# Quantised attention: chains of tiles accumulated in PSUM, with the bank multiplied in place by the ratio of two scales between tiles

**Trace summary.** One profiled execution on the slowest core, in us unless ns is written; L12 is line 12 of the kernel. 1 busy time (PEld: TensorE's weight loads), 2 busy tenths in 40 slices (PEclk: granted clock), 3 DMA queues, 4 the chain that ended last, 5 costly groups with the idle time before them and its releaser, 6 DMA issues. The chain is left out here.

```text
span 485.8 us, 11373 instructions; the slowest of 8 cores (477.3 to 485.8 us)
## 1 busy us (share of the span) xinstructions
PE 398.6 (82%) x3969; PEld 349.0 (72%) x3969; DVE 394.4 (81%) x961; ACT 321.9 (66%) x997; POOL 302.6 (62%) x257
## 2 busy tenths in 40 slices
PE   3839796769699499996598898998899899969786
PEld 2828776757487488886588787897788785958465
DVE  2787618468966978899999999998878895869995
ACT  1526632537574248986579889889888994666562
POOL 0453002467832229989899888787789898546652
PEclk9968799779989789998799999999999995889899
DMA  6999950146777079999999999999999999991001
GB/s 180 333 335 314 327 191 1 43 134 216 223 247 256 12 230 332 330 332 338 314 338 336 329 319 327 346 316 315 324 331 329 340 321 326 332 354 52 0 0 45
DMA packets 37724, 122.26 MB, mean 252 GB/s; under 512 B 7442, under 2 KB 7954, under 8 KB 37412
## 3 DMA queue, kind: packets, MB, share of 16 engines
q1 hardware_dynamic: 34434, 120.45, 75.3%
q10 hardware_dynamic: 3234, 1.09, 1.0%
HBM read 120.99 MB, written 0.52 MB: 250 GB/s over the span
## 5 line engine op out<-in xcount | busy, mean ns | idle before, releaser
L234 POOL TENSOR_TENSOR WL<-ring,WH 128x512 fp32r<-128x512 f32 x54 | 77.7, 1456 | 61.5 <-ACT WH L225 61.5
L1680 PE MATMUL g_bank<-g_low_XH,ring 128*128 128x128 f16 x768 | 96.0, 225 | 15.5 <-DVE g_low_acc L1412 13.3
L1412 DVE SCALAR_TENSOR_TENSOR g_low_acc<-g_bank,g_low_ST,g_low_acc 128x128 f32<-128x128 f32 x380 | 101.6, 340 | 4.4 <-PE g_bank L1681 3.2
L1681 PE MATMUL g_bank<-g_low_XL,ring 128*128 128x128 f16 x768 | 96.0, 225 | 0.0
L1680 PEld LDWEIGHTS g_bank<-g_low_XH,ring 128*128 128x128 fp8e4 x768 | 77.0, 101 | 20.7 <-issue 16.6
L225 ACT ACTIVATE WH<-ring 128x512 fp32r<-128x512 f32 x116 | 67.3, 626 | 20.5 <-PE f_bank L251 12.6
L1681 PEld LDWEIGHTS g_bank<-g_low_XL,ring 128*128 128x128 fp8e4 x768 | 77.5, 101 | 1.4 <-issue 1.3
L234 DVE TENSOR_TENSOR WL<-ring,WH 128x512 fp32r<-128x512 f32 x62 | 63.8, 1069 | 16.2 <-ACT WH L225 16.1
L1363 POOL TENSOR_TENSOR g_low_acc<-g_low_acc,g_z 128x512 f32<-128x512 f32 (+1 forms) x54 | 67.7, 1254 | 9.4 <-ACT g_z L1572 3.4
L1412 DVE SCALAR_TENSOR_TENSOR g_acc_o<-g_bank,g_low_STO,g_acc_o 128x128 f32<-128x128 f32 x248 | 66.8, 343 | 4.0 <-PE g_bank L1681 3.9
L1680 PE MATMUL g_bank<-g_CH,ring 128*128 128x128 f16 x512 | 64.2, 226 | 4.9 <-ACT g_z L1572 3.5
(11 more groups left out here) (335 smaller groups left out, 853.2 us busy)
## 6 DMA issues: line engine op xcount, KB each, us to landing
ring<-in_g_stream SPq DMA_DIRECT2D x160, 512.0 KB, 11.2
ring<-in_m_stream SPq DMA_DIRECT2D x26, 512.0 KB, 19.2
ring<-in_f_stream SPq DMA_DIRECT2D x24, 512.0 KB, 18.5
ring<-in_a_stream SPq DMA_DIRECT2D x8, 512.0 KB, 15.3
residual<-in_x SPq DMA_DIRECT2D x4, 256.0 KB, 6.0
early<-in_a_read SPq DMA_DIRECT2D x1, 1024.0 KB, 12.6
early<-in_m_read SPq DMA_DIRECT2D x1, 1024.0 KB, 4.8
early<-in_g_scale_rows SPq DMA_DIRECT2D x1, 768.0 KB, 6.8
```

The costliest lines, as they stand in the source:

```text
L234: eng.tensor_tensor(self.WL[n % PART_SLOTS][:, :], self.tile(name, t), f32(self.WH[n % PART_SLOTS][:, :]), ALU.subtract).then_inc(self.lo_ ...
L1412: dve.scalar_tensor_tensor(out=dst, in0=src, scalar=scale, in1=dst, op0=ALU.mult, op1=ALU.add)\
L1680: pe.matmul(y, codes[:, c], high, start=True, stop=False)
L1681: mm = pe.matmul(y, codes[:, c], low, start=False, stop=True)
```

**Timings so far.**

| | before |
|---|---|
| device time, median of 3 (lowest to highest) | 490.48 us (487.59 to 496.88) |
| profiled execution, its own time / its span | 487.67 us / 485.8 us |
| span of the cores in it | 477.3 to 485.8 us |
| busy over the span: TensorE / VectorE / ScalarE / GpSimd | 398.6 / 394.4 / 321.9 / 302.6 us |
| read from HBM in the span | 120.99 MB, 250 GB/s |

**Reference program.**

```python
# H = 2048, NH, NKV, HD = 32, 8, 128, GS = 128, ZERO = 8.0
def _dequant_matmul(x, qw, scales):
    w = (qw.astype(jnp.float32) - ZERO) * jnp.repeat(scales, GS, axis=0)
    return x @ w
q = _dequant_matmul(hidden_states, qw_q, scales_q).reshape(b, s, NH, HD).transpose(0, 2, 1, 3)
k = _dequant_matmul(hidden_states, qw_k, scales_k).reshape(b, s, NKV, HD).transpose(0, 2, 1, 3)
v = _dequant_matmul(hidden_states, qw_v, scales_v).reshape(b, s, NKV, HD).transpose(0, 2, 1, 3)
...
q = _apply_rope(q, cos, sin)
k = _apply_rope(k, cos, sin)
...
scores = jnp.einsum('bhqd,bhkd->bhqk', q, k) / math.sqrt(HD)
scores = jnp.where(causal[None, None], scores, jnp.finfo(scores.dtype).min)
attn = jax.nn.softmax(scores.astype(jnp.float32), axis=-1).astype(q.dtype)
ctx = jnp.einsum('bhqk,bhkd->bhqd', attn, v)
ctx = ctx.transpose(0, 2, 1, 3).reshape(b, s, NH * HD)
return _dequant_matmul(ctx, qw_o, scales_o)
```

**Change tried.** Output columns are now made by 16 chains: 12 for v, k and q (16 tiles each), four for the output projection (32 tiles each). A chain keeps one PSUM bank from its first tile to its last; only the first product has `start`. After tile k the whole bank is multiplied in place by scale(k)/scale(k+1), and after the last tile by that tile's scale, so all earlier tiles end with the right factor. The multiply of one tile is one VectorE instruction of 128x512 or four ScalarE instructions of 128x128; which engine takes which tile is settled when the program is built. The accumulators, the `z` buffers and GpSimd's additions are gone. Six banks hold chains, and a static order (`tile_order`) interleaves up to six open chains, if it can with three other tiles between two of one chain. The order of the stream in DRAM follows it. The term of the zero point is added by a small product into the chain's own bank, and rope reads the bank. The ratios of v, k and q are computed in nine small steps on ScalarE, VectorE and GpSimd in the MLP stage, those of the output projection in the attention.

```diff
--- before.py
+++ after.py
+COLS = D // NT
+
+CHAINS = [(m, i) for m, i in SETS if m != "o"] + [("o", n) for n in range(COLS)]
+QKV_CHAINS = len(CHAINS) - COLS
+CHAIN_BANKS = 6
+SETTLE = {"v": 4, "k": 12, "q": 9}
+BEGIN, APART = 10, 18
+SCORES, MAX, EXP, INVERT, NORMALISE, TURN, COPY, VALUES, HIGH, LOW, SUM, SUM_ADD = 0, 0, 5, 7, 10, 14, 16, 20, 23, 26, 33, 35
+CONTEXT = LOW + 2
+SHARES = (6, 6, 4, 4, 2, 2)
...
+def length(chain):
+    return NH if chain[0] == "o" else KD
+
+
+def bank_of(n):
+    return n % CHAIN_BANKS if n < QKV_CHAINS else n - QKV_CHAINS
+
+
+def tile_order():
+
+
+    order, done, credit, used = [], [0] * len(CHAINS), [0] * len(CHAINS), [-99] * len(CHAINS)
+    last, begins = {}, []
+
+    def open_(n, t):
+        if done[n] == length(CHAINS[n]):
+            return False
+        m, _ = CHAINS[n]
+        if done[n] == 0:
+            before = [x for x in range(n) if bank_of(x) == bank_of(n)]
+            if any(x not in last or t < last[x] + SETTLE[CHAINS[x][0]] for x in before):
+                return False
+        if m == "o":
+            i = done[n] // REP
+            return i < len(begins) and t >= begins[i] + CONTEXT
+        return True
+
+    while len(order) < G_TILES:
+        t = len(order)
+        ready = [n for n in range(len(CHAINS)) if open_(n, t)]
+        for at, n in enumerate(ready[:len(SHARES)]):
+            credit[n] += SHARES[at]
+        for gap in (4, 3, 2, 1):
+            found = [n for n in ready[:len(SHARES)] if t - used[n] >= gap]
+            if found:
+                break
+        n = max(found, key=lambda n: (credit[n], -n))
+        order.append((n, done[n]))
+        done[n] += 1
+        credit[n] -= sum(SHARES)
+        used[n] = t
+        if done[n] == length(CHAINS[n]):
+            last[n] = t
+            if CHAINS[n][0] == "q":
+                begins.append(max(t + BEGIN, begins[-1] + APART if begins else 0))
+    return order, last, begins
+
+
+ORDER, LAST_TILE, BEGINS = tile_order()
...
+class Ratios:
...
+    STEPS = 9
...
+    def scalar(self, eng):
+        self.begin(eng, 0)
+        eng.activation(self.size, self.scales, ACT.Abs).then_inc(self.done, 1)
+
+    def vector(self, eng, n):
+        self.begin(eng, n)
+        top = self.least[:, 0, :, :]
+        if n == 1:
+            step = eng.tensor_reduce(top, self.size, AXX, ALU.max)
+        elif n == 2:
+            step = eng.tensor_scalar(top, top, 2.0 ** -70, 2.0 ** -100, ALU.mult, ALU.max)
+        elif n == 4:
+            step = eng.tensor_tensor(self.ratios, self.size, self.every(0), ALU.is_lt)
+        else:
+            step = eng.reciprocal(self.size, self.ratios)
+        step.then_inc(self.done, 1)
+
+    def pool(self, eng, n):
+        self.begin(eng, n)
+        if n == 3:
+            step = eng.tensor_scalar(self.least[:, 1, :, :], self.least[:, 0, :, :], 2.0, None, ALU.mult)
+        elif n == 5:
+            step = eng.tensor_tensor(self.ratios, self.ratios, self.every(1), ALU.mult)
+        elif n == 6:
+            step = eng.tensor_tensor(self.ratios, self.ratios, self.scales, ALU.add)
+        else:
+            part = self.ratios[:, :, :, 0:self.count - 1]
+            step = eng.tensor_tensor(part, part, self.size[:, :, :, 1:], ALU.mult)
+        step.then_inc(self.done, 1)
+
...
+    RATIO_AT = {14: 0, 16: 1, 17: 2, 18: 3, 20: 4, 22: 5, 24: 6, 26: 7, 28: 8}
...
+        work = {True: 0, False: 0}
+        asked = {}
+        for i, at in enumerate(BEGINS):
+            for step, vector, amount in ((MAX, True, 120), (EXP, False, 220), (INVERT, True, 20), (NORMALISE, False, 120), (COPY, False, 60),
+                                         (HIGH, False, 60), (LOW, True, 70), (SUM_ADD, True, 30)):
+                asked.setdefault(at + step, []).append((vector, amount))
+        for (m, _), slot in LAST_OF.items():
+            if m in "qk":
+                asked.setdefault(slot + ROTATE, []).append((True, 140 if m == "q" else 200))
+        by_vector, count, scaled_count = [], {True: 0, False: 0}, []
+        for slot in range(G_TILES):
+            for vector, amount in asked.get(slot, ()):
+                work[vector] = max(work[vector], PACE * slot) + amount
+            ends = {vector: max(work[vector], PACE * slot) + (68 if vector else 113) for vector in (True, False)}
+            vector = ends[True] <= ends[False]
+            work[vector] = ends[vector]
+            by_vector.append(vector)
+            count[vector] += 1
+            scaled_count.append(count[vector])
...
-            def pair(n, k, p):
...
-                pool.tensor_tensor(dst, dst, src, ALU.add).then_inc(z_added, 1)
...
-            def merge(n):
...
+            def tile(t, n, k):
+                pass
...
-            def pair(n, k0, p):
...
-                        dve.scalar_tensor_tensor(out=dst, in0=src, scalar=scale, in1=dst, op0=ALU.mult, op1=ALU.add)\
-                           .then_inc(summed, 1)
+            def tile(t, n, k):
+                if not by_vector[t]:
+                    return
+                dve.wait_ge(st.codes_used, t + 1)
+                if n >= QKV_CHAINS and k == 0:
+                    dve.wait_ge(ratios.done, Ratios.STEPS)
+                if n < QKV_CHAINS:
+                    scales = MS[:, n, k, :]
+                else:
+                    scales = MO[:, n - QKV_CHAINS, :, k]
+                dst = target(n, k)
+                dve.tensor_tensor(blocks4(bank(n)[:, :]) if dst is None else dst[:, :, :], blocks4(bank(n)[:, :]),
+                                  scales.unsqueeze(2).broadcast_to([P, 4, P]), ALU.mult).then_inc(scaled[True], 1)
...
-            def pair(n, k0, p):
...
-                        last = act.activation(dst, bank[:, (2 * e + j) * P:(2 * e + j + 1) * P], ACT.Copy, scale=scale)
-                last.then_inc(z_done, 1)
+            def load_router():
+
+                act.wait_ge(zero_done, len(ended))
+                act.dma_start(env["early"][:, :, 0:AR], t["f_router"]).then_inc(env["router_loaded"], 16)
+
+            def tile(t, n, k):
+                if by_vector[t]:
+                    return
+                act.wait_ge(st.codes_used, t + 1)
+                if n >= QKV_CHAINS and k == 0:
+                    act.wait_ge(ratios.done, Ratios.STEPS)
+                dst = target(n, k)
+                for j in range(4):
+                    src = bank(n)[:, j * P:(j + 1) * P]
+                    scale = MS[:, n, k, j:j + 1] if n < QKV_CHAINS else MO[:, n - QKV_CHAINS, j, k:k + 1]
+                    last = act.activation(src if dst is None else dst[:, j, :], src, ACT.Copy, scale=scale)
+                last.then_inc(scaled[False], 1)
...
+            def zero(chain):
...
-                    c = at // 4 * NT + j * P
-                    mm = pe.matmul(scalar_bank(turn_of_zero[n])[:, j * P:(j + 1) * P], SN[strip, c // P, :], XS[strip, :],
-                                   start=True, stop=True)
+                    c = n // 4 * NT + j * P
+                    mm = pe.matmul(bank(n)[:, j * P:(j + 1) * P], SN[strip, c // P, :], XS[strip, :], start=False,
+                                   stop=j == 3, skip_group_check=True)
                 mm.then_inc(zero_done, 1)
...
-            def pair(n, k0, p):
...
-                            pe.matmul(y, codes[:, c], high, start=True, stop=False)
-                            mm = pe.matmul(y, codes[:, c], low, start=False, stop=True)
-                    mm.then_inc(*((y_dve, 1), (st.codes_used, 2))[half])
+            def tile(t, n, k):
+                chain = CHAINS[n]
+                if t % GROUP == 0:
+                    st.wait_loaded(pe, "g", t)
+                if k:
+                    wait_scaled(pe, chain, k - 1)
+                else:
+                    for before in [x for x in range(n) if bank_of(x) == bank_of(n)][-1:]:
+                        wait_settled(pe, CHAINS[before])
+                if chain[0] == "o":
+                    if k % REP == 0:
+                        pe.wait_ge(ctx_low, k // REP + 1)
+                    high, low = CH[k // REP][:, k % REP, :], CL[k // REP][:, k % REP, :]
+                else:
+                    if n == 0 and k % 4 == 0:
+                        pe.wait_ge(x_low, k // 4 + 1)
+                    elif n < 4 and k == 0:
+                        pe.wait_ge(x_low, 4)
+                    high, low = XH[:, k, :], XL[:, k, :]
+                codes = st.codes(t)
+                for j in range(4):
+                    c = slice(j * P, (j + 1) * P)
+                    pe.matmul(bank(n)[:, c], codes[:, c], high, start=k == 0 and j == 0, stop=False, skip_group_check=True)
+                    mm = pe.matmul(bank(n)[:, c], codes[:, c], low, start=False, stop=j == 3, skip_group_check=True)
+                mm.then_inc(st.codes_used, 1)
...
-            def zero_o(n):
+            def turn_output(n):
 
                 strip = slice(32 * n, 32 * n + NH)
+                wait_scaled(pe, ("o", n), NH - 1)
```

(120 more changed lines are left out.)

254 lines of the change are left out of this document (59 added, 195 removed).

**Forecast.** VectorE's multiply-adds were taken to bound the attention, with TensorE the limit afterwards. 28 us of idle time, less 14 for waits, 2 for ratios and 2 at the end, gave 10 us off 490.5: 480 us, range 469 to 491.

**Effect.** New time over old: 1.0232, so slower.

The changed kernel took 499.25 us (median; 497.6 to 502.3) against 490.62 us before (487.59 to 496.88): a ratio of 1.0232, 95% interval 1.0169 to 1.0294. It is slower, by about 9 us; whether by more than 2% the interval leaves open. In some executions the cores of one die ran at a lower clock and the time was longer: the ratios, and from here on all medians and ranges, leave these out (the 496.88 us above is one).

What follows compares the result with a forecast made beforehand.

Steps and rivals of the forecast that it cites:

- That the multiplies would be cheap: Quantised attention: one multiply does a whole tile in about 0.68 us on VectorE, or four blocks in 1.14 us on ScalarE.
- That VectorE set the attention's pace, so that its relief would let TensorE run through: Quantised attention: VectorE, busy 218.16 of 240 us, sets the pace; afterwards TensorE keeps its 212 us and becomes the limit.
- 2 us for the ratio steps: MLP stage: computing the ratios there, on engines that the stage needs, costs 2 us.
- That 28 us of idle time could go and half would be given back to round trips: Quantised attention: 28 us of TensorE's idle time could go; 14 us given back as products wait for multiplies queued behind softmax.
- That the delivery allows the attention to end about 20 us earlier: Attention's end: the other 136 code groups need 217 us at 329 GB/s, so it can't end before about 397 us.
- That the routed layer keeps its pace: Routed layer behind the attention: it keeps its pace after the change.
- The strongest counter-case: Attention: TensorE waits out round trips at most of 128 output tiles, 0.16 us more each, 20 us in all; slower 0.09.

**Why the prediction was wrong.**

The prediction was 480 us, 2% faster; measured were 499.25 us against 490.62, a ratio of 1.0232. **The main cause is the nine small steps that compute the ratios of v, k and q in the MLP stage: they lengthened it from 79.9 to 92.4 us.** Without them the changed kernel took 489.05 us, and the kernel before with only them added took 501.24 us. A second term was wrong by about as much: the attention was to become 12 us shorter (28 us of TensorE's idle time, less 14 for waits and 2 at the end) and became 0.7 us shorter. With that alone the kernel would have stayed level with the one before, as it does without the steps; the steps make it slower.

- *That the multiplies would be cheap* was right. 0.68 us for a tile on VectorE and 0.286 us for a block on ScalarE were forecast, 0.69 and 0.28 were measured; about two tiles of three went to VectorE.
- *That VectorE set the attention's pace, so that its relief would let TensorE run through* did not come out. Between like points of the stage VectorE's busy time fell from 218 to 170 us of 240 and TensorE's idle time stayed at 27 to 28 us. A full engine next to one busy for 88% isn't proof of a queue behind it: TensorE's wait for VectorE's work on the banks, 13.3 us on core 4, was as long afterwards. The change put new waits into the chains at the same time, so what VectorE's load cost before isn't read from this.
- *2 us for the ratio steps* is the step that failed and turned the sign. They were priced as if they were short work for engines with room. Core 4 shows four steps on VectorE of 1.56, 0.18, 1.49 and 4.94 us, 8.2 us together, and four on GpSimd of 0.35, 2.19, 3.55 and 2.90 us, 9.0 together. VectorE's 29 weight splits in the stage went from 31.5 to 36.2 us beside them. 8.2 + 4.7 = 12.9 us is close to the 12.7 us that core 4's MLP stage grew by (80.5 to 93.2). In that stage TensorE waits for VectorE's results in order (4.8 us before, 10.9 us after, for `m_unit` alone), so this work had no slack to hide in. With the reciprocal alone left out, 4.94 us long, the stage took 87.4 us instead of 92.4.
- TensorE's granted clock in the second half of that stage fell on core 4 from a mean of 0.94 to 0.83: it ran a larger part of the stretch at 1.2 instead of 2.4 GHz. It stood at the lower level from 131.5 to 138.3 us, from within a wait of 4.46 us on, and from 145.2 to 155.3 us, from 0.7 us behind a wait of 2.2 us through one of 4.64 us. The 150 matmuls were busy 28.4 instead of 24.7 us. With the steps taken out it was 0.94 again, so it is a consequence. It hardly cost anything of its own: cores 0 and 1 had a mean of 0.73 there and were busy 31.4 and 31.3 us, yet this half took 42.1 and 41.9 us on them and 41.2 to 43.0 us on the others.
- *That 28 us of idle time could go and half would be given back to round trips* was wrong in its size and reason. Up to VectorE's last instruction the attention became 2.4 us shorter (257.4 to 255.0). With all multiplies but a chain's last left out it was 246.1, 11 us less than on the same chip with them (256.9), and TensorE then waited 22.5 us for codes on core 4, so what the multiplies and their waits cost by themselves isn't read from it. The ratio steps for the output projection, in the same stage, had no price in the prediction. Once the transfers were issued later they were worth 5.2 us (257.4 to 252.1); one reciprocal of 3.35 us stands among them. Even then the attention was 6.3 us shorter than before, not 12.
- *That the delivery allows the attention to end about 20 us earlier* was wrong. The arithmetic took the landing of the last code tile as the floor. But the stage ends with a barrier that SyncE reaches only after it has issued the next stage's 24 transfers, through a queue that is full. On core 4 the 136 transfers of codes that were counted are 71.3 MB; from 180 us to SyncE's last issue at 423.8 us 80.24 MB were moved at 329 GB/s, which fills these 244 us. With the multiplies left out VectorE finished the stage 14.4 us before the routed layer began. With the ratio steps of the MLP stage left out that wait was 5.0 us, and with the last 14 issues moved behind the barrier as well 0.9 us. The floor before was thus 0.5 to 4.2 us away, core by core, not 20: on core 4 SyncE ended at 423.8 and VectorE at 428.0 us. It isn't the whole reason: with the last 14 issues moved VectorE's end still came after 256.4 us, 1 us less than before, and only leaving out the output projection's ratio steps as well brought it to 251.2.
- *That the routed layer keeps its pace* was right: 57.0 us before and after.
- The strongest counter-case named 500 us, but by TensorE waiting for round trips at the output tiles. The time came near by luck, the mechanism is refuted: the attention did not become longer, and the kernel with the multiplies between the tiles and their waits left out took 500.17 us.

What stays open: how the other 7.5 us of the MLP stage divide between GpSimd's steps and VectorE's three short ones. On core 4, with the reciprocal left out, VectorE's three short steps take 3.2 us and its splits 4.2 us more than without any steps (35.9 against 31.7), but no run takes out GpSimd's steps alone. Open is also what a later issue of the transfers would give the kernel before; there VectorE, not SyncE, was last on every core. And open is what keeps the attention at 252.1 us with the issues moved and all ratio steps left out; TensorE's wait for the multiplies was 9.3 us of it on core 4.

**What to carry to other kernels.**

Price preparatory work where it is put, not where it is used: take each operation's own duration for its size and access pattern, ask for whom the engine's next result is due, and add the slowdown of the engine that shares with it. One long instruction on an engine that feeds another in order cost its full length here (4.94 us long, 5.0 us of the stage).

Before counting idle time as a gain, look at what else must reach the stage's end: an engine that only issues transfers for the next stage can be the last one there, and then faster compute doesn't shorten the stage.

**What the runs showed of the hardware.**

- A reciprocal on VectorE costs several multiplies: 3353 ns for 128x512 against 694 ns for a multiply of the same size from PSUM, and 4941 ns for 128x768. The Trainium skill, "VectorE: DVE Perf Modes", section "First, the fixed hardware budget", says that it is an iterative divide with a repeat count of 8. The trace agrees that it is slow; it took 4.8 times the multiply.
- VectorE's weight splits (two inputs in SBUF, 128x512) took 2.1 us each while GpSimd worked on ratios and splits, and 0.6 us each at 151 us, when GpSimd was idle. The Trainium skill, "SBUF — State Buffer", section "Who interferes with whom", has it that a VectorE instruction with two SBUF inputs contends with a GpSimd instruction that reads SBUF; the trace agrees.
- An addition on GpSimd of 768 elements a partition, in the order chain, column, tile of a table laid out chain, tile, column, took 3.55 us, where 512 elements in order took 1.26 and 1.28 us at the end of the same stage and 1.72 to 1.75 us beside VectorE's splits. It may be the stride or the sharing with VectorE; no run separates them.
- SyncE's issue of a 512 KB transfer took 0.33 us in the median for the codes of the kernel before, which landed 11.2 us after it (median). For the routed layer's 24 transfers on core 4 it took 1.2 to 1.4 us in the median before, after and with the multiplies left out, and in the last of these up to 4.05 us for a transfer of codes. There transfers landed 19.4 us after issue, which at 325 GB/s is 12 transfers of 0.524 MB, an estimate of how many were under way.
